# Aggregating a graph layer's edge groups in two parts instead of three

### Which function is being tuned?

```python
def reference(x, src, dst, edge_weight, W, b, gate_w, gate_b, w1, b1, w2, b2):
    # graph layer
    f = layernorm(x)
    msgs = f[src] * edge_weight[:, None]                 # 212500 x 256
    agg = segment_sum(msgs, dst, num_segments=12500)
    x = x + agg @ W.T + b
    # mixture of experts, one expert for a token
    t = layernorm(x)
    probs = softmax(t @ gate_w + gate_b)
    idx, prb = argmax(probs), max(probs)
    pos = (place of the token in the queue of its expert)
    kept = pos < ceil(1.25 * 12500 / 8)
    y = relu(t @ w1[idx] + b1[idx]) @ w2[idx] + b2[idx]  # 256 -> 1024 -> 256
    return x + nan_to_num(y * prb * kept)
```

### Which lines change?

Groups 12 to 96 are handled in two parts of 9 and 8 columns; the raw groups and the last group keep their thirds. Past the raw groups the ring has three buffers of 9 columns in place of four of 6, laid over the same memory (27 columns, 24 before). The slots stay three to a group: the third slot of a group in halves has no aggregation, and the rest of its work stays in it. The space reserved for DMA descriptors is set to 8192 bytes of each partition (the default is 16384). The first target of each part and its checks are computed in another layout.

```diff
+HALVES = 3
...
+    chunks, ring = chunks_of(tiles, group, edge_tiles)
     columns = -(-(n + TWIN) // GWIN) * GWIN
     queue = -(-(n + PADS) // P) * P
-    return dict(tiles=tiles, group=group, subs=subs, quarters=quarters, columns=columns, queue=queue,
-                real=real)
+    return dict(tiles=tiles, group=group, chunks=chunks, ring=ring, columns=columns, queue=queue,
+                edge_tiles=edge_tiles)
+
+
+Chunk = namedtuple("Chunk", "slot group q start size quarters buffer at free used arrived")
+
+
+def chunks_of(tiles, group, edge_tiles):
+
+    third, half = -(-group // 3), -(-group // 2)
+    ring = max(RING * third, HALVES * half)
+    plan = []
+    for g in range(tiles):
+        if RAW_GROUPS <= g < tiles - 1:
+            parts = [(q, q * half, min(half, group - q * half)) for q in range(2)]
+        else:
+            parts = [(q, q * third, min(third, group - q * third)) for q in range(3)]
+        for q, start, size in parts:
+            if g * group + start < edge_tiles:
+                plan.append((g, q, start, size))
+    chunks, owner, uses, columns = [], {}, {}, {}
+    raw = 3 * RAW_GROUPS
+    for k, (g, q, start, size) in enumerate(plan):
+        buffer, at = (k % RING, (k % RING) * third) if k < raw else (
+            RING + (k - raw) % HALVES, ((k - raw) % HALVES) * half)
+        free = max((owner[c] for c in range(at, at + size) if c in owner), default=None)
+        owner.update({c: k for c in range(at, at + size)})
+        uses[buffer] = uses.get(buffer, 0) + 1
+        columns[buffer] = columns.get(buffer, 0) + size
+        chunks.append(Chunk(3 * g + q, g, q, start, size, [(size + 3 - h) // 4 for h in range(4)], buffer, at, free,
+                            4 * uses[buffer], 16 * columns[buffer]))
+    return chunks, ring
...
     for t in range(-2, real - 1):
-        if t >= 0:
-            events.append(("mm", t))
+        k = chunk_at.get(t)
+        events.append(("slot", t))
+        if k is not None:
+            events.append(("mm", k))
...
-        events.append(("turn", t))
-        events.append(("add", t))
+        if k is not None:
+            events.append(("turn", k))
+            events.append(("add", k))
...
-        msg = sb("msg", [P, RING * SUBS[0], D])
-        onehot = sb("onehot", [P, RING * SUBS[0], QWIN])
+        msg = sb("msg", [P, RCOLS, D])
+        onehot = sb("onehot", [P, RCOLS, QWIN])
...
+            def gather(k):
+                chunk = CHUNKS[k]
+                if k == 0:
                     pool.wait_ge(s_src[0], 16)
-                if t == 6:
+                if k == 6:
                     pool.wait_ge(s_src[1], 16)
-                if t >= RING:
-                    pool.wait_ge(s_mm[u], summed(t - RING))
-                for j in range(SUBS[q]):
-                    col = g * G + OFF[q] + j
+                if chunk.free is not None:
+                    pool.wait_ge(*summed(chunk.free))
+                for j in range(chunk.size):
+                    col = column(k) + j
                     pool.indirect_dma_start(
-                        out=msg[:, m + j, :], out_offset=None, in_=x if t < RAW else ln_dram,
-                        in_offset=bass.IndirectOffsetOnAxis(ap=src_sb[:, col:col + 1], axis=0)).then_inc(s_msg[u], 16)
+                        out=msg[:, chunk.at + j, :], out_offset=None, in_=x if k < RAW else ln_dram,
+                        in_offset=bass.IndirectOffsetOnAxis(ap=src_sb[:, col:col + 1], axis=0)
+                    ).then_inc(s_msg[chunk.buffer], 16)
...
-            for t in range(REAL):
+                    routed.setdefault(min(now + lag, CHUNKS[-1].slot), []).append(key[0])
+            chunk_at = {chunk.slot: k for k, chunk in enumerate(CHUNKS)}
+            for t in range(CHUNKS[-1].slot + 1):
                 if t == RAW:
                     general()
-                gather(t)
+                if t in chunk_at:
+                    gather(chunk_at[t])
...
-                    if not RAW <= t + 3 < RAW + 3:
+                    if t + 3 < RAW:
                         prep(t + 3)
+                    elif t >= RAW:
+                        prep(t + 2)
...
-    nc = bacc.Bacc("TRN2", target_bir_lowering=False, num_devices=1)
+    nc = bacc.Bacc("TRN2", target_bir_lowering=False, num_devices=1, dynamic_dma_scratch_size=8192)...
             def aggregate(t):
-                g, q, u, m = third(t)
+                chunk = CHUNKS[t]
                 if t < RAW:
                     pe.wait_ge(s_norm, t + 1)
                 else:
-                    pe.wait_ge(s_msg[u], arrived(t))
-                if t < 3 or RAW <= t < RAW + 3:
+                    pe.wait_ge(*arrived(t))
+                if t < 3 or RAW <= t < RAW + 2:
                     pe.wait_ge(s_onehot, t + 1)
```

More of the change, by code:

```diff
@@ L1 @@
+from collections import namedtuple
 from contextlib import ExitStack
@@ L70, in visits_after, with schedule_of @@
     return min(n + 1 - slack, turn + 1 - lag + -(-5 * (n - turn) // 4))
-def schedule_of(tiles, experts, tokens, real):
+def schedule_of(tiles, experts, tokens, chunks):
     thirds = 3 * tiles
-    assert real == thirds - 1
+    real = thirds - 1
+    chunk_at = {chunk.slot: k for k, chunk in enumerate(chunks)}
+    assert real - 1 in chunk_at and thirds - 3 in chunk_at and max(chunk_at) == real - 1
     raw = 3 * RAW_GROUPS
@@ L202, in schedule_of @@
     first, second = queue[0][0], queue[1][0]
-    events += [("mm", real - 1), ("tn", c)]
+    final = len(chunks) - 1
+    events += [("slot", real - 1), ("mm", final), ("tn", c)]
     once("hl", first)
     once("hn", first)
-    events += [("turn", real - 1), ("add", real - 1), ("lg", c)]
+    events += [("turn", final), ("add", final), ("lg", c)]
     once("tf", first)
@@ L254, in schedule_of @@
     turned = sum(kind == "th" for kind, *_ in order)
-    closing = order.index(("mm", real - 1))
+    closing = order.index(("mm", final))
     pending = min(v for i, (kind, v) in enumerate((e + (0,))[:2] for e in order) if kind == "z" and i > closing)
@@ L267, in gnn_moe_kernel @@
     HALF = FC // 2
-    NT, G, SUBS, NC, QUEUE, QUARTERS, REAL = (sizes[q] for q in (
-        "tiles", "group", "subs", "columns", "queue", "quarters", "real"))
-    T = 3 * NT
+    NT, G, CHUNKS, RCOLS, NC, QUEUE, REAL_COLS = (sizes[q] for q in (
+        "tiles", "group", "chunks", "ring", "columns", "queue", "edge_tiles"))
+    T = len(CHUNKS)
     COLS = NT * G
-    OFF = [0, SUBS[0], SUBS[0] + SUBS[1]]
-    QOFF = [[OFF[q] + sum(QUARTERS[q][:h]) for h in range(4)] for q in range(3)]
+    LONGEST = max(c.size for c in CHUNKS)
     LAST_ROWS = N - (NT - 1) * P
@@ L277, in gnn_moe_kernel @@
     RAW = 3 * RAW_GROUPS
-    PLAN = schedule_of(NT, E8, N, REAL)
+    PLAN = schedule_of(NT, E8, N, CHUNKS)
     EVENTS, V, FULL, BATCHES, AFTER, TURNED, PENDING = (PLAN[q] for q in (
@@ L285, in gnn_moe_kernel @@
     W2 = FC * D + D
-    assert max(V - NT, 0) * D + (V - FULL) * ROW <= RING * SUBS[0] * D
+    assert max(V - NT, 0) * D + (V - FULL) * ROW <= RCOLS * D and G + 3 <= RCOLS
     assert V <= RAW_GROUPS * G and D == 2 * P and E8 == 8 and LAST_ROWS > 0 and NC * KD >= NT * D and V - NT <= G
@@ L316, in gnn_moe_kernel @@
         plan_i, base_i = ints[0:1, 0:4 * V], ints[32:33, 0:T]
-        offs = sb("offs", [P, NT, 3])
+        offs = sb("offs", [P, T])
         shift = sb("shift", [P, 2, TWIN])
@@ L397, in gnn_moe_kernel @@
         at += COLS
-        firsts = space[:, at:at + 12 * NT].rearrange("p (q h g) -> p q h g", q=3, h=4)
-        at += 12 * NT
+        firsts = space[:, at:at + 4 * T].rearrange("p (h k) -> p h k", h=4)
+        at += 4 * T
         ln_small = space[:, at:at + LN_BUFS * LN_TILES * 10].rearrange("p (u t c) -> p u t c", u=LN_BUFS, c=10)
         at += LN_BUFS * LN_TILES * 10
-        raw_small = space[:, at:at + 2 * SUBS[0] * 10].rearrange("p (u t c) -> p u t c", u=2, c=10)
-        at += 2 * SUBS[0] * 10
+        raw_small = space[:, at:at + 2 * LONGEST * 10].rearrange("p (u t c) -> p u t c", u=2, c=10)
+        at += 2 * LONGEST * 10
         chk = space[:, at:at + 16]
@@ L418, in gnn_moe_kernel @@
         s_lnmv, s_lnsd, s_lnsc, s_lny = sem("s_lnmv"), sem("s_lnsd"), sem("s_lnsc"), sem("s_lny")
-        s_msg = [sem(f"s_msg{u}") for u in range(RING)]
+        s_msg = [sem(f"s_msg{u}") for u in range(RING + HALVES)]
         s_rawmv, s_rawsd, s_rawsc, s_norm = sem("s_rawmv"), sem("s_rawsd"), sem("s_rawsc"), sem("s_norm")
         s_onehot, s_shift = sem("s_onehot"), sem("s_shift")
-        s_mm = [sem(f"s_mm{u}") for u in range(RING)]
+        s_mm = [sem(f"s_mm{u}") for u in range(RING + HALVES)]
         s_pair, s_turned, s_added = sem("s_pair"), sem("s_turned"), sem("s_added")
@@ L482, in rows_of, with arrived, summed, column @@
             return LAST_ROWS if n == NT - 1 else P
[L484 to L494, removed]
+        def arrived(k):
+            return s_msg[CHUNKS[k].buffer], CHUNKS[k].arrived
+        def summed(k):
```

(113 more changed lines are left out.)

6 lines of the change are left out of this document (2 added, 4 removed).

### Where does the old version spend its time?

How to read it: one execution, slowest core, us unless ns; L and a number is a source line. 1 busy time by engine, 2 the same in 40 slices (tenths; PEclk the granted TensorE clock), 3 DMA queues, 4 the chain that set the end, 5 groups by cost and what they waited for, 6 DMA issues and landing times.

```text
span 2412.4 us, 33596 instructions
## 1 busy us (share of the span) xinstructions
PE 1809.1 (75%) x9784; PEld 1177.5 (49%) x9784; DVE 1085.0 (45%) x5802; ACT 1088.2 (45%) x2562; POOL 1792.9 (74%) x1868
## 2 busy tenths in 40 slices
PE   3444566666888887787787787787987877888899
PEld 1212233334655554454444444544654545555698
DVE  8877433334555433434434434344434434344431
ACT  6777333223555443443443434443444444444343
POOL 7777777777777777777777777777777777777465
PEclk9999955556999998888888878888988988988899
DMA  7776333335555553545345454534555455555468
GB/s 240 230 226 200 105 106 112 111 114 190 160 159 158 160 190 115 155 116 190 117 116 191 118 187 118 190 115 158 153 193 157 118 189 158 170 173 182 137 235 322
DMA packets 139629, 394.13 MB, mean 163 GB/s; under 512 B 36117, under 2 KB 62741, under 8 KB 128806
## 3 DMA queue, kind: packets, MB, share of 16 engines
q0 software_dynamic: 89472, 243.63, 33.7%
q1 hardware_dynamic: 46276, 135.53, 16.1%
q10 hardware_dynamic: 3698, 12.80, 1.5%
HBM read 496.09 MB, written 40.76 MB: 223 GB/s over the span
## 4 chain that ended last, share of the span: by engine, by line
POOL 68%; issue 22%; PE 7%; DVE 2%; DMA 1%; ACT 1%; SPq 0%; POOLq 0%; ACTq 0%; DVEq 0%
POOL msg L658 64%; POOL rows_by_expert L684 4%; PE ps L1017 3%; PE ps L1005 3%; DMA msg<-normed,src_sb 0%; PE ps L905 0%; PE ps L987 0%; DMA hin<-rows_by_expert 0%; SPq L616 0%; DVE aggT L1093 0%; DVE aggT L1089 0%; PE ps L979 0%; DVE wsl L1186 0%; ACT hmid L822 0%; PE ps L914 0%
## 5 line engine op out<-in xcount | busy, mean ns | idle before, releaser
L658 POOL DMA_INDIRECT msg<-normed,src_sb x1457 | 1397.3, 959 | 443.9 <-issue 443.9
L905 PE MATMUL ps<-msg,onehot 128*32 128x256 f32 x3322 | 425.0, 497 | 400.0 <-DMA msg<-normed,src_sb 319.2
L1230 DVE TENSOR_TENSOR aggT<-aggT,ps 128x192 f32 x293 | 103.7, 354 | 901.5 <-PE ps L914 895.3
L784 ACT COPY pairs<-ps 128x256 f32<-128x256 f32 x293 | 111.9, 382 | 748.3 <-PE ps L905 738.6
L905 PEld LDWEIGHTS ps<-msg,onehot 128*32 128x32 f32 x3322 | 137.1, 127 | 579.9 <-DMA msg<-normed,src_sb 384.4
L1017 PE MATMUL ps<-wsl,hmid 128*128 128x256 f32 x1680 | 399.6, 392 | 1.8 <-ACT hmid L822 1.8
L987 PE MATMUL ps<-wsl,hTf 128*128 128x512 f32 x680 | 362.8, 683 | 0.0
L1017 PEld LDWEIGHTS ps<-wsl,hmid 128*128 128x128 f32 x1680 | 320.1, 196 | 71.1 <-issue 29.3
L914 PE MATMUL ps<-shift,pairs 128*128 128x96 f32 x1172 | 237.3, 335 | 94.7 <-ACT pairs L784 94.7
L822 ACT ACTIVATE hmid<-ps,wsl 128x128 f32<-128x128 f32 x840 | 229.7, 382 | 119.0 <-PE ps L1005 73.8
L914 PEld LDWEIGHTS ps<-shift,pairs 128*128 128x128 f32 x1172 | 191.7, 232 | 160.2 <-ACT pairs L784 156.5
(11 more groups left out here) (134 smaller groups left out, 2249.7 us busy)
## 6 DMA issues: line engine op xcount, KB each, us to landing
wsl<-in_wsecond SPq DMA_DIRECT2D x105, 1152.0 KB
wsl<-in_wfirst SPq DMA_DIRECT2D x105, 1028.0 KB
msg<-normed,src_sb POOLq DMA_INDIRECT x1457
xrow<-in_x SPq DMA_DIRECT2D x97, 128.0 KB, 2.2
wsl<-in_x SPq DMA_DIRECT2D x24, 512.0 KB, 4.2
normed<-wsl ACTq DMA_DIRECT2D x24, 512.0 KB, 3.1
hin<-rows_by_expert SPq DMA_DIRECT2D x89, 130.0 KB, 2.7
msg<-in_x,src_sb POOLq DMA_INDIRECT x204
```

Of the source, the lines that this page charges most:

```text
L658: pool.indirect_dma_start(out=msg[:, m + j, :], out_offset=None, in_=x if t < RAW else ln_dram, in_offset=bass.IndirectOffsetOnAxis(ap=src ...
L784: nc.scalar.copy(pairs[:, t % 2, :], ps[:, t % 2, 0:D]).then_inc(s_pair, 1)
L905: last = nc.tensor.matmul(ps[h * QWIN:(h + 1) * QWIN, t % 2, 0:D], onehot[:, j, :], msg[:, j, :], start=i == 0, stop=i == QUARTERS[q][h] - 1)
```

### What were the times without the change?

| | us |
|---|---|
| median of 3 runs | 2415.79 (2414.44 to 2416.68) |
| profiled execution | 2414.36 |
| its span | 2412.4 |
| TensorE matmul busy | 1809.1 (75%) |
| GpSimd busy | 1792.9 (74%) |
| VectorE busy | 1085.0 (45%) |
| ScalarE busy | 1088.2 (45%) |

### What was predicted before the run?

GpSimd's stream of gathers was taken to set the pace. From 2415.8 us, 0 for the gathers, plus 2 for the backlog, minus 3 for interference gave about 2415; predicted 2414 us, range 2403 to 2424.

### What happened to the run time?

Change in run time: +0.45%.

The changed kernel took 2425.99 us (median of 9 runs, 2422.02 to 2428.61), the kernel before 2415.47 us (10 runs, 2411.21 to 2418.88): 1.0045 of the time, 95% interval 1.0035 to 1.0055, 10.5 us slower.

What follows compares the result with a forecast made beforehand.

Steps and rivals of the forecast that it cites:

- The diff keeps all of them, one per column, so GpSimd still ends its last gather near 2224 us.: GpSimd's stream past the raw groups: all 1457 gathers stay, at 1.25 us per column, 1841.2 us, adding 0 us.
- That the last group's first part meets one slot more of backlog, "perhaps 2 us".: Tail after the last gather, otherwise unchanged at about 188 us: one slot more of backlog adds perhaps 2 us.
- That less interference gives back 3 us: GpSimd's gathers, 959 ns on average where most take 0.95 us: 13 us could shrink slightly, counted as 3 us less.
- That the work saved on ScalarE, VectorE and TensorE is not on the path.: 85 groups lose one part each, 62 us on ScalarE and VectorE, plus some transposing matmuls; none on the path.
- A buffer comes free with the same warning as before: Buffer reuse: two parts of 17 columns lie in between where three did, about 21 us, covering TensorE's slots of work.
- a stall on the smaller descriptor space only as a risk: Slower case: GpSimd would have to stall on the three buffers or the smaller descriptor scratch; chance of slower 0.18.

### Why was the prediction wrong?

The forecast was 2414 us, 2403 to 2424, with a chance of 58% for no change; the kernel took 2426.0 us, 10.5 us (0.45%) more than before. Two causes were found: a longer setup that delays GpSimd's gathers near the start (5.2 us), and a backlog of TensorE behind the last, larger parts (3.4 us by the traces).

- **"The diff keeps all of them, one per column, so GpSimd still ends its last gather near 2224 us."** This step failed: the last gather starts at 2230.02 us, 7.05 us later than before. The count and the price of a gather did stay (1457 gathers past the raw groups, 1396.8 us busy and 444.0 us between them, against 1397.3 and 443.9), but the stream has a wait near its start for which the forecast has no term. The new layout of the first targets has three patterns of groups, so 28 small matmuls in place of 12 prepare the first targets. TensorE needs 12.07 instead of 5.41 us for them, the first aggregation starts at 37.81 instead of 32.61 us, and GpSimd's 24th gather, the first into a used buffer, waits 4.62 instead of 0.49 us for it. From 60 to 2200 us nothing in GpSimd's stream shrinks to make up for it (0.30 us between two instructions throughout), so the delay reaches the end: with thirds kept in every group and only the new layout, with 32 such matmuls, and the smaller descriptor space, the 24th gather is 8.1 us late and the kernel took 2422.6 us, 7.6 us more than before; with a fifth buffer for the raw groups (the first 12), which removes the wait and leaves the setup, the changed kernel fell from 2426.0 to 2421.5 us. This is the main cause of the measured outcome: 5.2 us of delay at the 24th gather, half of the 10.5 us, of which the fifth buffer took back 4.0 (against the kernel before in the same series) to 4.5. Most of the other 1.85 us of the last gather's delay are longer scatters to the expert queues.
- **That the last group's first part meets one slot more of backlog, "perhaps 2 us".** The mechanism was right, the size too small. TensorE waits 6.97 us for the last half and then works off two slots; the chain that ends last leaves GpSimd there, 17.9 us ahead of the last gather. The final aggregation slips by 2.2 us relative to the last gather, and the loads of the last input rows, which wait for the expert pass ahead of it, by 4.8 us. The second layer of the first expert pass behind the last gather starts 23.7 us after it with halves at the end, in both traces of such kernels, and 19.6 to 20.5 us in the four with thirds there. With five raw buffers, putting the last five groups back to thirds took the kernel from 2421.5 to 2417.1 us, so this term is 3.4 us by the traces and about 4.4 by the times. The traces of before and after differ by more at the end (189.4 and 195.6 us from the last gather), but 2.8 us of that come later, where executions differ by as much without the halves. Together, 4.0 to 4.5 + 4.4 of the 10.5 us are shown by removal; about 2 us are left, near the limit of the measurement.
- **That less interference gives back 3 us**, because most gathers take 950 ns but their mean is 959. It did not come in the changed kernel: the gathers still average 959 ns, the 98 scatters to the expert queues went from 96.0 to 98.0 us, and the gathers of the raw groups from 197.2 to 198.4 us. In the two other kernels with halves the gathers took 2 us less (957 and 958 ns), but the scatters took 96.8 and 98.4 us, against 96.0 to 96.1 in the three with thirds. So GpSimd gains next to nothing; why the scatters are longer is open.
- **That the work saved on ScalarE, VectorE and TensorE is not on the path.** Right. TensorE lost 47.8 us of busy time, VectorE 59.5 and ScalarE 29.0, and none of it shows. Part of TensorE's saving went to slower matmuls: the 680 of the first expert layer took 683 ns each before and 746 after (683 to 690 in the three traces with thirds, 746 to 749 in the three with halves), and the granted clock was lower too (0.860 and 0.838).
- **"A buffer comes free with the same warning as before", and a stall on the smaller descriptor space only as a risk.** Right: the changed kernel shows no wait for a buffer after the raw groups, and the kernel before with 8 KB of descriptor space alone took 2414.7 us against 2415.0.

### What carries over to other kernels?

When one engine issues a steady stream and sets the pace, cost a change by every place where that stream can wait, the very first reuse of a buffer above all: a few microseconds of setup at 35 us were still there at 2230 us, and one more buffer took 4.0 to 4.5 us back. A finer case distinction in a layout multiplies small instructions, and these cost by their number. Larger parts save work but hand it over in larger lumps. Here that cost nothing measurable where the consumer had time to catch up, and 3 to 4 us at the last hand-over, so the last groups deserve smaller parts than the middle. And the end of one profiled execution is not a typical end: mark a point midway through the tail and compare it over all traces before a difference is put down to the change.

### What did the runs show of the hardware?

- A broadcast matmul from one row costs about 0.22 us for each of its two instructions, with 98 columns (5.41 us / 24) as with a mix of 1, 12 and 85 (12.07 us / 56, and 13.78 us / 64 in the kernels with 32 of them).
- With 208 parts in place of 293, TensorE's granted clock between 300 and 2200 us is lower: 0.83 before and 0.80 after, with TensorE 1489.3 and 1429.8 us busy (0.82 and 0.83 in the three traces with thirds, 0.80 and 0.81 in the three with halves). The Trainium skill, "TensorE: Matmul & The Clock Gate", Part 1: The HAM clock gate, says that the gate follows how busy TensorE has been recently; these two stretches agree. Single windows agree less well: ahead of the last gather the clock was 0.64 after a wait of 6.97 us and 0.95 after one of 2.24 us, but 0.78 after one of 2.72 us.
- The mean clock of a whole execution does not set the time of this kernel. Of 27 executions of the kernel before on one chip, 16 had 0.850 to 0.859 and 11 had 0.903 to 0.915, and both groups have a median of 2415.0 us.
- 8192 bytes of descriptor space for each partition serve indirect DMAs of 128 rows at one in 1.25 us as well as 16384 do (0.9993 of the time, 0.9984 to 1.0002).
